# A two-layer transformer kernel: the first statistics wait for X alone, and the order of the work comes from a table of due times

**Profiler page.** One profiled execution on the slowest core, in us unless ns is written; L12 is line 12 of the kernel. 1 busy time (PEld: TensorE's weight loads), 2 busy tenths in 40 slices (PEclk: granted clock), 3 DMA queues, 4 the chain that ended last, 5 costly groups with the idle time before them and its releaser, 6 DMA issues. The chain is left out here.

```text
span 3147.3 us, 57994 instructions
## 1 busy us (share of the span) xinstructions
PE 2887.6 (92%) x19128; PEld 1683.7 (53%) x19128; DVE 2138.7 (68%) x5111; ACT 1953.1 (62%) x4167; POOL 1495.4 (48%) x2258
## 2 busy tenths in 40 slices
PE   5999999999999999999999989998889899999991
PEld 2445543555354445445543545354444358999991
DVE  3796787889788878878887888688766733111115
ACT  3676686776767676767676776766546354444442
POOL 4564482567267537734682666265714522111115
PEclk9999999999999999999999999998989899999996
DMA  4001321233132213221431222032234349999995
GB/s 110 24 12 51 101 64 55 64 79 91 34 101 65 71 32 107 51 74 31 111 85 37 78 68 78 27 102 72 74 125 104 103 154 332 325 326 324 326 328 162
DMA packets 264462, 358.82 MB, mean 114 GB/s; under 512 B 30558, under 2 KB 235486, under 8 KB 257808
## 3 DMA queue, kind: packets, MB, share of 16 engines
q1 hardware_dynamic: 254960, 336.97, 36.2%
q0 software_dynamic: 6480, 17.58, 1.6%
q10 hardware_dynamic: 2768, 1.06, 0.1%
HBM read 292.55 MB, written 64.86 MB: 114 GB/s over the span
## 5 line engine op out<-in xcount | busy, mean ns | idle before, releaser
L1651 ACT ACTIVATE quant<-ps,nbias,sc 128x512 f32<-128x512 f32 x1024 | 789.8, 779 | 227.7 <-DVE nbias L1503 129.5
L1267 POOL TENSOR_SCALAR quant<-quant,rstep 128x512 f16<-128x512 f32 x1024 | 712.3, 696 | 428.5 <-DVE rstep L1509 186.8
L1523 DVE TENSOR_REDUCE m<-ps 128x1 f32<-128x512 f32 (+3 forms) x1024 | 558.3, 582 | 222.5 <-PE ps L1817 136.7
L1500 DVE TENSOR_REDUCE nmax_beside_scale<-ps 128x2 f32<-128x1024 f32 x512 | 622.0, 1218 | 69.6 <-PE ps L1786 63.4
L2215 ACT ACTIVATE hT<-moe_ps,expert_b 128x128 f32<-128x128 f32 x568 | 207.4, 367 | 270.0 <-PE moe_ps L2129 231.6
L1515 DVE TENSOR_SCALAR big<-ps 128x1024 bf16<-128x1024 f16 x512 | 348.4, 680 | 31.3 <-PE ps L1794 28.0
L1817 PE MATMUL ps<-kst,qst 96*128 96x512 bf16 (+3 forms) x1024 | 321.3, 352 | 42.2 <-DVE m L1523 25.2
L1794 PEld LDWEIGHTS ps<-id,quant 128*128 128x128 f16 x4096 | 252.9, 99 | 174.3 <-POOL quant L1267 80.6
L1794 PE MATMUL ps<-id,quant 128*128 128x128 f16 x4096 | 321.1, 222 | 23.6 <-DVE big L1515 11.9
L1670 ACT ACTIVATE big<-ps 128x256 f32<-128x256 f32 (+1 forms) x608 | 251.7, 468 | 89.7 <-PE ps L1842 47.4
L1839 PE MATMUL ps<-qst,kst 108*128 108x512 bf16 (+3 forms) x1024 | 287.3, 345 | 18.3 <-ACT big L1670 9.1
(11 more groups left out here) (294 smaller groups left out, 4799.8 us busy)
## 6 DMA issues: line engine op xcount, KB each, us to landing
e_w<-in_L_xattn_e_w_dram SPq DMA_DIRECT2D x70, 1024.0 KB, 7.4
quant<-in_L_xattn_e_w_dram SPq DMA_DIRECT2D x36, 1024.0 KB, 7.5
uT<-in_L_xattn_e_w_dram SPq DMA_DIRECT2D x36, 1024.0 KB, 6.8
wring<-in_L_xattn_ff_w_dram SPq DMA_DIRECT2D x96, 256.0 KB, 2.8
parts<-parts_sb SPq DMA_DIRECT2D x64, 384.0 KB, 3.0
qst<-parts SPq DMA_DIRECT2D x32, 768.0 KB, 5.8
kst<-parts SPq DMA_DIRECT2D x32, 384.0 KB, 4.8
plain_rows<-rows_in SPq DMA_DIRECT2D x71, 140.0 KB, 2.6
```

The lines of the kernel that those rows point to most:

```text
L1267: nc.gpsimd.tensor_scalar(pq[:, u % 2, h, :], probs[:, u % 2, h, :], rstep[:, u % 2, h:h + 1], HALF_ROUND, ALU.mult, ALU.add).then_inc(SIG ...
L1500: nc.vector.tensor_reduce(nmax[:, s, RING_AT[n % 2]:RING_AT[n % 2] + 2], ps[:, a:a + 2, :], AX.X, ALU.max, negate=True).then_inc(SIG["M"], 1)
L1523: nc.vector.tensor_reduce(m32[:, g % 2, t, h:h + 1], bank(("A", B, s, n))[:, 0:width], AX.X, ALU.max, negate=True).then_inc(SIG["am"], 1)
L1651: nc.scalar.activation(probs[:, u % 2, h, :], ps[:, BANKS[("S", B, s, u)][h], :], ACT.Exp, bias=nbias[:, u % 2, h:h + 1], scale=sc[:, s:s ...
```

**Timings so far.**

| | us |
|---|---|
| median of 3 runs | 3154.45 |
| lowest, highest | 3153.74, 3160.7 |
| span of the profiled execution | 3147.3 |
| TensorE busy | 2887.6 (92%) |
| VectorE busy | 2138.7 (68%) |
| ScalarE busy | 1953.1 (62%) |
| GpSimd busy | 1495.4 (48%) |

**Computes.**

```python
def layer0(x, context):                  # 8 x 512 x 256, 16 heads of 16
    h1 = _ln(x, ln1_g, ln1_b)
    x = _attn(h1, h1, ...) + x           # q, k, v and the softmax are rounded to 8 bits
    h2 = _ln(x, ln2_g, ln2_b)
    x = _attn(h2, context, ...) + x      # the same
    h3 = _ln(x, ln3_g, ln3_b)
    a, g = jnp.split(h3 @ ff_w1 + ff_b1, 2, axis=-1)
    return a * jax.nn.gelu(g, approximate=False) @ ff_w2 + ff_b2 + x

def layer1(x, context):
    x = _layernorm(x + _attn(x, x, x, ..., causal=True), ln1_g, ln1_b)
    x = _layernorm(x + _attn(x, context, context, ..., causal=False), ln2_g, ln2_b)
    return _layernorm(x + _moe(x, ...), ln3_g, ln3_b)   # 2 of 8 experts, FF = 1024
```

**Patch.** It has five parts. The first statistics no longer wait for the scale factors of the rounding: these get a semaphore of their own and are worked out behind the statistics of batch 0 (`set_steps`). The columns of the first norm are issued ahead of the scale factors on ScalarE's queue. ScalarE runs one small activation before its first wait for data. In the plan, the load of the first X takes SyncE 42 us and lands after 7 us. And `URGENT` is replaced by `DUE`, a due time in units of 50 ns (written as gaps) for each step of each batch, about 1,560 lines; `program_order` takes, of all steps whose predecessors are placed, the one with the lowest due time.

```diff
-AHEAD = 84
...
 TIMES = {
-    "AV": (216, 389), "E": (755, 777), "LC": (500, 3000), "LR": (500, 8000), "LX": (500, 3000), "M": (1121, 1212),
+    "AV": (216, 389), "E": (755, 777), "LC": (500, 3000), "LR": (500, 8000), ("LX", True): (42000, 7000), ("LX", False): (500, 3000), "M": (1121, 1212),
...
-URGENT = {
-    ("A", 3): (133536, 113145, 237023, 266612), ("A", 4): (33371, 21778, -19736, 186228),
...
+DUE_UNIT = 50
+DUE = {
...
+    ("LX", 0): {
+        0: "10",
+        1: "0",
+        2: "850",
+        3: "860",
+        4: "12455",
+        5: "18068",
+        6: "23647",
+        7: "29275",
+    },
...
+    ("qi", 0): {
+        0: "418 10",
+        1: "3917 9",
...
+    ("st", 0): {
+        0: "151 18",
+        1: "277 17",
+        2: "2506 46",
...
     if kind == "Q":
         return TIMES[kind, n % 2]
+    if kind == "LX":
+        return TIMES[kind, B == 0]
     return TIMES[kind]
...
-COUNT = {}
-
-
-def urgency(kind, B, s, n):
-
-    offsets = URGENT.get((kind, s), (0,))
-    return offsets[len(offsets) * n // COUNT[kind, s]] if len(offsets) > 1 else offsets[0]
+def due_times():
+
+    due = {}
+    for (kind, s), batches in DUE.items():
+        for B, gaps in batches.items():
+            t = 0
+            for n, gap in enumerate(gaps.split()):
+                t += DUE_UNIT * int(gap)
+                due[kind, B, s, n] = t
+    return due
 
...
-    steps = program_steps()
-    for kind, B, s, n in steps:
-        COUNT[kind, s] = max(COUNT.get((kind, s), 0), n + 1)
+    steps, due = program_steps(), due_times()
     number = {e: n for n, e in enumerate(steps)}
-    left, followers, ready = {}, collections.defaultdict(list), {}
+    left, followers, ready = {}, collections.defaultdict(list), dict.fromkeys(steps, 0)
     for e, behind in steps.items():
         left[e] = len(set(behind))
-        ready[e] = 0
         for b in set(behind):
             followers[b].append(e)
-    waiting = {engine: [] for engine in ON}
-    for e in steps:
-        if not left[e]:
-            waiting[ENGINE[e[0]]].append(e)
+    able = [(due[e], number[e], e) for e in steps if not left[e]]
     free = dict.fromkeys(ON, 0)
-    begun, ended, bank_of = {}, {}, {}
...
-    to_end, followed = {}, dict(left)
-    line = [e for e in steps if not followed[e]]
-    for e in line:
-        for f in followers[e]:
-            followed[f] -= 1
-            if not followed[f]:
-                line.append(f)
-    for e in reversed(line):
-        to_end[e] = lasts(*e) + max([to_end[f] + hop(e, f) for f in followers[e]], default=0)
-    rank = {e: to_end[e] + urgency(*e) for e in steps}
-
-    while len(begun) < len(steps):
-        able = []
-        for engine, line in waiting.items():
-            for e in line:
-                t = max(ready[e], free[engine])
-                if e[0] in SERIAL_JOBS and e[3] % pieces_of(e[0], e[2]) == 0:
-                    room = bank_for(e)
-                    if room is None:
-                        continue
-                    t = max(t, room[1])
-                if e[0] == "AV2" and e[3] == 0 and held[6] is not None:
-                    drained = ended.get(drain_of(*held[6]))
-                    if drained is None:
-                        continue
-                    t = max(t, drained)
-                able.append((t, engine, e))
-        first, engine, _ = min(able, key=lambda c: c[0])
-        t, _, e = min([c for c in able if c[1] == engine and c[0] <= first + AHEAD], key=lambda c: (-rank[c[2]], c[0], number[c[2]]))
+    while able:
+        entry = min(able)
+        able.remove(entry)
+        e = entry[2]
+        kind, B, s, n = e
+        engine = ENGINE[kind]
+        t = max(ready[e], free[engine])
+        if kind in SERIAL_JOBS and n % pieces_of(kind, s) == 0:
+            room = bank_for(e)
+            if room is None:
+                put_off.append(entry)
+                continue
+            t = max(t, room[1])
+        if kind == "AV2" and n == 0 and held[6] is not None:
+            drained = ended.get(drain_of(*held[6]))
+            if drained is None:
+                put_off.append(entry)
+                continue
+            t = max(t, drained)
...
-        kind, B, s, n = e
         if kind in SERIAL_JOBS and n % pieces_of(kind, s) == 0:
-            bank = bank_for(e)[0]
-            held[bank] = e
-            bank_of[e] = bank
+            bank_of[e] = bank_for(e)[0]
+            held[bank_of[e]] = e
...
-        waiting[engine].remove(e)
-        begun[e] = t
         free[engine] = t + takes(*e)
         ended[e] = t + lasts(*e)
         order.append(e)
@@ -703,7 +2207,10 @@
             left[f] -= 1
             ready[f] = max(ready[f], ended[e] + hop(e, f))
             if not left[f]:
-                waiting[ENGINE[f[0]]].append(f)
+                able.append((due[f], number[f], f))
+        able += put_off
+        put_off = []
+    assert len(ended) == len(steps)
     return order, bank_of
...
-        s_w = sem("steps_and_first_gain_loaded")
+        s_w = sem("steps_loaded")
+        s_first = sem("first_gain_loaded")
...
         FIRST_COLS = ("ln1_g", "ln1_b")
-        NFIRST = 8 + len(FIRST_COLS) * KT
+        SETS, STEPS = 16, 8
...
-            pool.wait_ge(s_set, CONSTS)
+            pool.wait_ge(s_set, SETS)
...
-            dve.wait_ge(s_w, 16 * NFIRST)
-            nc.vector.reciprocal(inv_step[:, :], step_in[:, :])
-            steps = step_in[:, :].rearrange("p (a n) -> p a n", a=2)
-            nc.vector.tensor_tensor(sc[:, 0:2], steps[:, :, 0], steps[:, :, 1], ALU.mult).then_inc(s_set, 1)
-            nc.vector.tensor_tensor(sc[:, 2:4], steps[:, :, 2], steps[:, :, 3], ALU.mult).then_inc(s_set, 1)
-            dve.wait_ge(s_set, 18)
-            nc.vector.tensor_scalar(sc[:, 0:2], sc[:, 0:2], SCALE, None, ALU.mult).then_inc(s_set, 2)
-            dve.wait_ge(s_set, 20)
-            nc.vector.tensor_copy(nmax[:, :, 4:6], sc[:, 0:2].unsqueeze(2).broadcast_to([P, 2, 2])).then_inc(s_set, 1)
-            nc.vector.tensor_copy(rsum[:, :, 4:6], inv_step[:, 3::4].unsqueeze(2).broadcast_to([P, 2, 2])).then_inc(s_set, 1)
-            dve.wait_ge(s_set, CONSTS)
+
+            def set_steps():
+
+                dve.wait_ge(s_w, 16 * STEPS)
+                nc.vector.reciprocal(inv_step[:, :], step_in[:, :])
+                steps = step_in[:, :].rearrange("p (a n) -> p a n", a=2)
+                nc.vector.tensor_tensor(sc[:, 0:2], steps[:, :, 0], steps[:, :, 1], ALU.mult).then_inc(s_set, 1)
+                nc.vector.tensor_tensor(sc[:, 2:4], steps[:, :, 2], steps[:, :, 3], ALU.mult).then_inc(s_set, 1)
+                dve.wait_ge(s_set, SETS + 2)
+                nc.vector.tensor_scalar(sc[:, 0:2], sc[:, 0:2], SCALE, None, ALU.mult).then_inc(s_set, 2)
+                dve.wait_ge(s_set, SETS + 4)
+                nc.vector.tensor_copy(nmax[:, :, 4:6], sc[:, 0:2].unsqueeze(2).broadcast_to([P, 2, 2])).then_inc(s_set, 1)
+                nc.vector.tensor_copy(rsum[:, :, 4:6], inv_step[:, 3::4].unsqueeze(2).broadcast_to([P, 2, 2])).then_inc(s_set, 1)
+                dve.wait_ge(s_set, CONSTS)
...
                     for i in range(2):
                         after(dve, "st", B, s, n, i + 1)
                         nc.vector.bn_aggr(mv[:, s, 2 * n + i, :], bn6[:, s, 2 * n + i, :]).then_inc(SIG["st"], 1)
+                    if (B, s, n) == (0, 0, 1):
+                        set_steps()
...
+            for n in FIRST_COLS:
+                for k in range(KT):
+                    act.dma_start(cols[n][:, k:k + 1], w[n][k * P:(k + 1) * P].rearrange("(p a) -> p a", a=1)).then_inc(s_first, 16)
             for i, n in enumerate(("d_q1", "d_k1", "d_v1", "d_w1", "d_q2", "d_k2", "d_v2", "d_w2")):
                 act.dma_start(step_in[:, i:i + 1], w[n].rearrange("(a n) -> a n", a=1).broadcast_to([P, 1])).then_inc(s_w, 16)
-            for n in FIRST_COLS:
-                for k in range(KT):
-                    act.dma_start(cols[n][:, k:k + 1], w[n][k * P:(k + 1) * P].rearrange("(p a) -> p a", a=1)).then_inc(s_w, 16)
-            act.wait_ge(s_set, CONSTS)
-            act.wait_ge(s_w, 16 * NFIRST)
+            act.wait_ge(s_set, SETS)
+            nc.scalar.activation(m_res[:, 0, 0, :], eps[:, :], ACT.Identity)
+            act.wait_ge(s_first, 16 * len(FIRST_COLS) * KT)
 
             for at, e in enumerate(ORDER):
                 here[0] = at
                 kind, B, s, n = e
+                if ENGINE[kind] == "ACT" and kind != "dT" and "steps" not in told:
+                    told.add("steps")
+                    act.wait_ge(s_set, CONSTS)
...
-            pe.wait_ge(s_set, CONSTS)
+            pe.wait_ge(s_set, SETS)
```

More of the change, by code:

```diff
@@ L145 @@
 OWN_RESULT = {("M", "nb"), ("R", "RS"), ("ki", "ki"), ("qi", "qi"), ("vi", "vi"), ("spk", "spk"), ("spq", "spq"), ("xn", "gb"), ("xn", "bi"), ("rs", "xn"), ("dy", "st"), ("rl", "rl")}
-URGENT = {
[28 rows of a table removed]
```

(21 more changed lines are left out.)

1140 lines of the change are left out of this document (added), and 442 rows, old and new, of tables (DUE, URGENT).

**Forecast.** The prediction took TensorE to bound the kernel where the change acts, with slack in fillers and idle time. It summed 3154 - 2 (start) - 32 (new order) = 3120 us, range 3085 to 3152.

**After the run.** Run time went down by 0.89%.

| | before | after |
|---|---|---|
| median | 3154.2 us | 3127.81 us |
| lowest, highest of 4 runs | 3153.74, 3160.7 | 3127.38, 3133.12 |
| span of the profiled execution | 3147.3 us | 3125.6 us |

The ratio is 0.9911, with a 95% interval of 0.9897 to 0.9925; by the medians the kernel is 26.4 us faster. The prediction said 3120 us.

What follows compares the result with a forecast made beforehand.

Steps and rivals of the forecast that it cites:

- The start gives almost nothing: Start of the kernel: first transposes some 7 us earlier, first scores near 54.65 us as before; 2 us counted.
- The new order gives 32 us: Step order: a finer table fills holes left by offsets shared by all batches; 34 us estimated, 32 taken.
- a slack of 345 us: TensorE up to the experts: about 205 us of fillers after the start plus near 140 us of idle.
- one middle stretch: A stretch of 281 us with TensorE busy 265.98 and 15 us idle, taken as near 140 us up to the experts.
- The gain comes as holes of that slack are filled: TensorE's fillers and idle up to the experts: a finer table fills holes, a tenth of the slack, 34 us.
- Most of it comes in the last two batches, at a granted clock of 0.95: Last two batches: more of the 34 us falls there, where the clock is 0.95 and less work is left to mix.
- The experts' phase doesn't change: The experts' phase at the end, some 590 us, was expected to stay the same.
- The way to the other side: In-order engines wait more often: 1 us idle at every 25th of 512 row-maximum steps, 20 us, 3174 us; slower: 0.08.

**Why the prediction came out near the time.**

The forecast was 3120 us, 34 us less than before; measured were 26.4 us less, 3127.81 us.

**The main cause of the gain is the new order of the steps, half of it from the last fifth of the way to the experts.** With the new order and the old start the kernel took 3124.11 us beside 3154.94 us, ratio 0.9906 (0.9889 to 0.9922); with the new start and the old order it took 3155.23 us, ratio 0.9998 (0.9989 to 1.0008).

- **The start gives almost nothing: right.** The forecast gave it 2 us, since the second batch's statistics stand ahead of the first rounding of q in VectorE's order (due 277 against 418 in the table), and the second X is issued behind all other loads. VectorE did wait for it until 48.60 us (forecast: about 49.7) and the first scores came at 53.21 us (forecast: near 54.65), though the first transposes ran at 24.35 us for 30.55. The plan lets the second X land at once, as its load is due at 0, ahead of the first X at 10, while on the chip it is issued at 44.38 us. With that load moved to 4.83 us the kernel took 3113.13 us, 12 to 15 us less than the changed kernel.
- **The new order gives 32 us: right in size, by luck.** Alone it measured 30.8 us, and 26.4 us together with the start on another chip. The forecast took a tenth of a slack of 345 us, and the tenth was a guess. The slack itself was too small: the idle time up to the experts, put at 140 us from one middle stretch, is 2558.51 - 2367.07 = 191.4 us in the trace.
- **The gain comes as holes of that slack are filled: mostly wrong.** The fillers went up, from 794 (215.4 us) to 862 (235.7 us). Idle time fell by 15.8 us over the run, 259.7 to 243.9: 6.7 us ahead of the first scores (31.7 to 25.0), where 26 of the 68 added fillers stand, 8.8 us in the last stretch ahead of the experts, and 0.2 us in the 1,930 us between (104.0 to 103.8). There the kernel became faster by less busy time alone: with the fillers taken off, TensorE's busy time fell from 1671.0 to 1653.1 us for the same matmuls. The guess met the total, but its mechanism holds for the last stretch only.
- **Most of it comes in the last two batches, at a granted clock of 0.95: partly right.** With the new order from the seventh batch's GELU on, and the old one ahead of it, the kernel gained 16.0 us; with the two exchanged, 18.4 us. That is half each, though the last part is only some 560 of the 2,560 us ahead of the experts, so per us it gains about three times as much. The clock isn't the reason there: that stretch has 0.95 before and after.
- **The experts' phase doesn't change: right.** 588.79 and 589.12 us.
- **The way to the other side** was a plan that doesn't fit the chip, so that engines wait for each other more often. The table is indeed wrong about the second X, but this wait was there before the change as well, so it cost nothing new; and the idle time of TensorE between the first scores and the last stretch didn't grow.

What stays open is why the same matmuls take less busy time. Two things are seen in the traces, and no run varied either by itself.

The first is the granted clock. An estimate of what it withheld is (1 - mean granted clock) x span: 91 us before and 97 us with the full change, so in these traces the full change owes nothing to it. With the new order and the old start it is 75 us, with the new start and the old order 107 us. So up to 16 us of the 28.5 us between the spans of the new order alone and of the kernel before (3118.8 for 3147.3) can be the higher clock. In either order the clock is higher with the old start: the profiled runs of one order and two starts differ in busy time by 8.6 and 12.1 us (2887.6 and 2896.2; 2881.7 and 2869.6), each time in the direction of the clock (0.971 and 0.966; 0.969 and 0.976). Why the clock differs isn't shown.

The second is the number of bursts. Between the first scores and the seventh batch's GELU TensorE stops 443 times before and 399 times after, for the same idle time in all. A lone filler is booked with 0.38 us, two in a row with 0.60 and three with 0.82, so each burst is booked with about 0.17 us of busy time beyond its matmuls. An estimate from these: 44 x 0.17 = 7.5 us of the 17.9 us. The last stretch has nearly as many stops in both kernels (134 and 132), and its longest single waits are in both orders: 7.18 us before and 6.51 us after, for the loads of the q parts.

**What to carry to other kernels.**

Before an early part of a start is made earlier, follow each in-order engine to its next wait: with the changed start alone, 12 us at the first transposes were worth nothing (3155.23 beside 3154.94 us), because VectorE next waited for a load that stood behind 44 us of other issues on one queue. When that wait is removed, look at the same queue again: with the second X issued early the new order gained 12 to 15 us more and the old one 6 us, as in the old one the context load behind it took over. A planned order is only as good as the landing times in it: compare its first dozen steps with the trace, above all loads that the plan takes as immediate. And read idle and busy time apart, stage by stage: over most of this kernel the idle time stayed, and the busy time of the same matmuls fell.

**What the runs showed of the hardware.**

The issue of loads by one engine was itself a bound. SyncE's queue in the kernel before, at the end of the loads of the start:

```profile
44.96 0.49 SPq L1099 DMA_DIRECT2D rb<-in_L_xattn_router_b_dram  x1
45.49 1.54 SPq L1072 DMA_DIRECT2D X<-in_x_dram  x3
```

The first X, 512 KB, landed 6.1 us after its issue; the turn of the second one came only at 45.49 us. Single issues took 0.4 to 1.8 us, and 68 of them stood ahead. The Trainium skill, page "DMA: Bandwidth & Descriptors", section "Issuing engines are not separate DMA queues", says that issuing from several engines saves only the issue time, which is usually small beside the transfer. For one load the trace agrees: the first X took 0.44 us to issue and 6.1 us to land. For the start as a whole it doesn't, as the issues ahead of the second X add up to 44.7 us, and its place among them was worth 12 to 15 us with the new order. No run here spread these loads over several engines.

TensorE's fillers at the start show both levels of its clock. Before, the first ones follow each other by 0.43 us (20.65, 21.05, 21.48, 21.91), and 29 weight loads later in the same row of fillers take 6.18 us, 0.213 us each; the engine did nothing before 20.65 us. The first pace is the level of 1.2 GHz, the second that of 2.4 GHz. The granted clock of the profile is 1.00 over both, so it doesn't show this slow beginning:

```profile
20.60:22.40 1.80, 1.75 (x5) 0.65 (x6) 1.77 (x8) 0.00 (x0) 0.00 (x0) 1.00 0.23 19
...
28.00:30.50 2.50, 2.50 (x13) 1.18 (x12) 0.00 (x0) 0.00 (x0) 0.28 (x1) 1.00 0.14 1
```

By the Trainium skill, page "TensorE: Matmul & The Clock Gate", section "Wait — 56ns, not 53.3ns?", such matmuls start 426.7 ns apart in the cold state and 215.7 ns in the warm one; the trace agrees (430 and 213 ns).
